# Small stages of image 0 in an order of their own

### What is the reference?

```python
# x is 8 images x 256 channels x 128 x 128, float32
xf = fftshift(fft2(x, norm='ortho'))
mag = abs(xf).mean(axis=1)
center = mag[:, h0:h0 + 7, w0:w0 + 7].reshape(B, 49)
params = relu(center @ w1 + b1) @ w2 + b2
kern = _aniso_kernels(params)          # arctan2, exp: 7x7 for each image, normalised
filt = conv(concat([xf.real, xf.imag]), kern, zero padding)
out_f = complex(einsum('bchw,oc->bohw', real_f, wr), einsum('bchw,oc->bohw', imag_f, wr))
return ifft2(ifftshift(out_f), norm='ortho').real + x
```

### Which lines change?

For image 0 alone the small stages get a list of slots of their own (`FIRST`); the lists of all other images keep their values under the name `LATER`. In `FIRST` the small stages lie in slots 0 to 27 where they lay in 0 to 57, the angles and the scale tables ahead of some of the spectrum's other stages, and gamma's 24 terms in six calls right at the corner parts. Image 1's groups get other slots, and a mix is given out one half at a time. The queue of loads takes residual tiles 0 to 7 ahead of image 1's groups 5 to 7, and mix tiles 4 and 5 ahead of residual tiles 8 to 15.

```diff
-AT_SPEC, AT_FREQ, AT_HID, AT_PAR, AT_EPS, AT_EPST, AT_TAB, AT_WKN, AT_KN, AT_KAP = 3, 4, 9, 12, 19, 20, 24, 28, 29, 32
-AT_BT = {0: 0, 5: 1, 8: 2, 11: 3}
-AT_BM = {1: 0, 6: 1, 10: 2, 14: 3}
-AT_INIT = {34: 0, 38: 1, 42: 2, 46: 3}
+LATER = dict(spec=3, freq=4, hid=9, par=12, eps=19, epst=20, tab=24, wkn=28, kn=29, kap=32,
+             bt={0: 0, 5: 1, 8: 2, 11: 3}, bm={1: 0, 6: 1, 10: 2, 14: 3}, init={34: 0, 38: 1, 42: 2, 46: 3},
+             pad={47: 0, 49: 1, 52: 2, 56: 3}, gt={49: 0, 50: 1, 53: 2, 57: 3},
+             total=5, mag=6, centre=7, rad=15, half=16, lam=18, expo=19, exp=21, norm=22, cmap=23)
...
-FIRST_RAW = {8: 0, 11: 1, 14: 2, 17: 3, 20: 4, 22: 5, 25: 6, 30: 7}
-FIRST_TURN = {12: 0, 14: 1, 17: 2, 20: 3, 22: 4, 24: 5, 27: 6, 33: 7}
-FIRST_MIX = {13: 0, 16: 1, 19: 2, 21: 3}
+FIRST = dict(spec=0, freq=1, hid=3, par=5, eps=13, epst=14, tab=11, wkn=15, kn=21, kap=16,
+             bt={2: 0, 6: 1, 8: 2, 10: 3}, bm={4: 0, 7: 1, 9: 2, 12: 3}, init={17: 0, 18: 1, 19: 2, 20: 3},
+             pad={23: 0, 24: 1, 25: 2, 26: 3}, gt={24: 0, 25: 1, 26: 2, 27: 3},
+             total=1, mag=1, centre=2, rad=6, half=6, lam=7, expo=7, exp=8, norm=8, cmap=9,
+             terms={15: [range(7)], 18: [range(7, 12)], 19: [range(12, 17)], 20: [range(17, 20), range(20, 23), range(23, 24)]})
+
+def slots_of(q):
+    return FIRST if q == 0 else LATER
+
+FIRST_RAW = {2: 0, 8: 1, 17: 2, 20: 3, 21: 4, 23: 5, 25: 6, 27: 7}
+FIRST_TURN = {12: 0, 14: 1, 18: 2, 21: 3, 22: 4, 24: 5, 26: 6, 28: 7}
+FIRST_MIX = {0: (0, 0), 1: (0, 1), 7: (1, 0), 10: (1, 1), 18: (2, 0), 19: (2, 1), 22: (3, 0), 24: (3, 1)}
...
                 load_front(1, g)
                 if g == 4:
                     load_mix(XS)
-            for t in range(RS):
+                    for t in range(RS // 2):
+                        load_res(t)
+            for t in range(XS + 1, 2 * XS):
+                load_mix(t)
+            for t in range(RS // 2, RS):
                 load_res(t)
             for t in range(TOTAL):
                 p, s = t // TILES, 2 * (t % TILES)
-                if 1 <= t and t + XS < TOTAL:
+                if XS <= t and t + XS < TOTAL:
                     load_mix(t + XS)
...
                     if s in FIRST_MIX:
-                        mix(FIRST_MIX[s], 0)
-                        mix(FIRST_MIX[s], 1)
+                        mix(*FIRST_MIX[s])
...
             def chain(q, s):
-                if s == AT_SPEC:
+                w = slots_of(q)
+                if s == w["spec"]:
                     bank_free("spec", q)
...
-                if s in AT_ROUND:
-                    gamma(k, s, AT_ROUND[s])
-                if s in AT_INIT:
-                    corner_part(k, AT_INIT[s])
+                if s in w["terms"]:
+                    for terms in w["terms"][s]:
+                        gamma(k, s, terms)
+                if s in w["init"]:
+                    corner_part(k, w["init"][s])
```

More of the change, by code:

```diff
@@ L99 @@
 TERM_SLOTS = [25, 26, 27, 27, 27, 28, 29, 30, 31, 31, 31, 32, 33, 35, 35, 35, 36, 37, 39, 39, 39, 40, 41, 43]
-AT_ROUND = {s: [i for i, at in enumerate(TERM_SLOTS) if at == s] for s in TERM_SLOTS}
+LATER["terms"] = {s: [[i for i, at in enumerate(TERM_SLOTS) if at == s]] for s in TERM_SLOTS}
 FLAT = [t for now in ROUNDS for t in now]
-AT_PAD = {47: 0, 49: 1, 52: 2, 56: 3}
-AT_GT = {49: 0, 50: 1, 53: 2, 57: 3}
-AT_TOTAL, AT_MAG, AT_CENTRE, AT_RAD, AT_HALF, AT_LAM, AT_EXPO, AT_EXP, AT_NORM, AT_CMAP = 5, 6, 7, 15, 16, 18, 19, 21, 22, 23
-FIRST_RAW = {8: 0, 11: 1, 14: 2, 17: 3, 20: 4, 22: 5, 25: 6, 30: 7}
-FIRST_TURN = {12: 0, 14: 1, 17: 2, 20: 3, 22: 4, 24: 5, 27: 6, 33: 7}
-FIRST_MIX = {13: 0, 16: 1, 19: 2, 21: 3}
+FIRST = dict(spec=0, freq=1, hid=3, par=5, eps=13, epst=14, tab=11, wkn=15, kn=21, kap=16,
[8 more added lines that the diff above has]
+FIRST_MIX = {0: (0, 0), 1: (0, 1), 7: (1, 0), 10: (1, 1), 18: (2, 0), 19: (2, 1), 22: (3, 0), 24: (3, 1)}
 def a_order():
@@ L117, in a_order @@
         q, f = p + 1, p + 2
+        w = slots_of(q)
         for s in range(SLOTS):
-            for at, name in ((AT_SPEC, "spec"), (AT_FREQ, "freq"), (AT_HID, "hid"), (AT_PAR, "par"), (AT_EPS, "eps"),
-                             (AT_EPST, "epst"), (AT_TAB, "tab"), (AT_WKN, "wkn"), (AT_KN, "kn"), (AT_KAP, "kap")):
-                if s == at:
+            for name in ("spec", "freq", "hid", "par", "eps", "epst", "tab", "wkn", "kn", "kap"):
+                if s == w[name]:
                     items.append((name, q, 0))
-            for at, name in ((AT_BT, "bt"), (AT_BM, "bm"), (AT_INIT, "init"), (AT_GT, "gt")):
-                if s in at:
-                    items.append((name, q, at[s]))
+            for name in ("bt", "bm", "init", "gt"):
+                if s in w[name]:
+                    items.append((name, q, w[name][s]))
             for at, name in ((AT_RAW, "raw"), (AT_TURN, "turn")):
@@ L541, in chain @@
                     last.then_inc(a_mm, 1)
-                if s == AT_FREQ:
+                if s == w["freq"]:
                     bank_free("freq", q)
@@ L547, in chain @@
                     last.then_inc(a_mm, 1)
-                if s in AT_BT:
-                    i = AT_BT[s]
+                if s in w["bt"]:
+                    i = w["bt"][s]
                     bank_free("bt", q, i)
@@ L555, in chain @@
                     last.then_inc(a_mm, 1)
-                if s in AT_BM:
-                    i = AT_BM[s]
+                if s in w["bm"]:
+                    i = w["bm"][s]
                     bank_free("bm", q, i)
@@ L564, in chain @@
                     last.then_inc(a_mm, 1)
-                if s == AT_HID:
+                if s == w["hid"]:
                     bank_free("hid", q)
@@ L570, in chain @@
                        start=False, stop=True).then_inc(a_mm, 1)
-                if s == AT_PAR:
+                if s == w["par"]:
                     bank_free("par", q)
@@ L575, in chain @@
                     mm(ps[:, A, 0:3], ones[0:1, :], b2_sb[:], start=False, stop=True).then_inc(a_mm, 1)
-                if s == AT_EPS:
+                if s == w["eps"]:
                     bank_free("eps", q)
@@ L581, in chain @@
                     last.then_inc(a_mm, 1)
-                if s == AT_EPST:
+                if s == w["epst"]:
                     bank_free("epst", q)
@@ L587, in chain @@
                     last.then_inc(a_mm, 1)
-                if s == AT_TAB:
+                if s == w["tab"]:
                     bank_free("tab", q)
@@ L596, in chain @@
                     last.then_inc(a_mm, 1)
-                if s == AT_WKN:
+                if s == w["wkn"]:
                     bank_free("wkn", q)
@@ L604, in chain @@
                     last.then_inc(a_mm, 1)
-                if s == AT_KN:
+                if s == w["kn"]:
                     bank_free("kn", q)
@@ L609, in chain @@
                     last.then_inc(a_mm, 1)
-                if s == AT_KAP:
+                if s == w["kap"]:
                     bank_free("kap", q)
@@ L613, in chain @@
                     mm(ps[0:49, A, 0:C], cmap[:], eps_t[:], start=True, stop=True).then_inc(a_mm, 1)
-                if s in AT_INIT:
-                    i = AT_INIT[s]
+                if s in w["init"]:
+                    i = w["init"][s]
                     bank_free("init", q, i)
@@ L619, in chain @@
                     last.then_inc(a_mm, 1)
-                if s in AT_GT:
-                    v = AT_GT[s]
+                if s in w["gt"]:
+                    v = w["gt"][s]
                     bank_free("gt", q, v)
@@ L715, in chain @@
                     copy(bmix[:, 512 * i:512 * i + width], ps[:, A, 0:width]).then_inc(a_read, 1)
-                if s == AT_SPEC:
+                if s == w["spec"]:
                     bank_full("spec", q)
                     copy(raw[:], ps[:, A, :]).then_inc(a_read, 1)
-                if s == AT_FREQ:
+                if s == w["freq"]:
                     bank_full("freq", q)
                     nc.scalar.activation(power[:], ps[0:32 + CENTRE_PAIRS, A, 0:C], ACT.Square).then_inc(a_read, 1)
-                if s == AT_MAG:
+                if s == w["mag"]:
                     act.wait_ge(power_set, q + 1)
@@ L725, in chain @@
                                          scale=(1.0 / (P * C)) ** 2).then_inc(mag_set, 1)
-                if s == AT_RAD:
+                if s == w["rad"]:
                     act.wait_ge(rsq_set, q + 1)
                     nc.scalar.activation(pc[:, 14:15], pc[:, 13:14], ACT.Sqrt).then_inc(rad_set, 1)
-                if s == AT_LAM:
+                if s == w["lam"]:
                     act.wait_ge(hsq_set, q + 1)
@@ L732, in chain @@
                     nc.scalar.activation(pc[:, 27:28], pc[:, 2:3], ACT.Exp).then_inc(lam_set, 1)
-                if s == AT_EXP:
+                if s == w["exp"]:
                     act.wait_ge(expo_set, q + 1)
                     nc.scalar.activation(g4[:], g3[:], ACT.Exp, scale=-1.0).then_inc(exp_set, 1)
```

(45 more changed lines are left out.)

### Where does the old version spend its time?

One profiled execution on the slowest core, in us unless ns is written; L12 is line 12 of the kernel. 1 busy time (PEld: TensorE's weight loads), 2 busy tenths in 40 slices (PEclk: granted clock), 3 DMA queues, 4 the chain that ended last, 5 costly groups with the idle time before them and its releaser, 6 DMA issues.

```text
span 1750.3 us, 35889 instructions
## 1 busy us (share of the span) xinstructions
PE 1676.9 (96%) x14658; PEld 1214.8 (69%) x14658; DVE 1024.9 (59%) x2205; ACT 596.8 (34%) x1017; POOL 758.4 (43%) x516
## 2 busy tenths in 40 slices
PE   4787999999999999999999999999999999999995
PEld 1345777777777777777777777777777777777774
DVE  0044776457754587456764577646774478655553
ACT  1333333333333332433333333333324333332221
POOL 0002445544445544434544443454544355555555
PEclk8988999999999999999999999999999999999998
DMA  9991999888898998979989889988889777788863
GB/s 369 374 402 53 337 345 348 310 312 316 325 381 285 318 335 335 358 277 343 353 309 337 303 314 353 360 304 309 328 324 364 258 258 253 267 286 301 304 236 132
DMA packets 149580, 541.51 MB, mean 309 GB/s; under 512 B 17394, under 2 KB 17657, under 8 KB 149418
## 3 DMA queue, kind: packets, MB, share of 16 engines
q1 hardware_dynamic: 112554, 404.99, 65.0%
q0 software_dynamic: 36864, 134.23, 19.4%
HBM read 404.94 MB, written 134.22 MB: 308 GB/s over the span
## 4 chain that ended last, share of the span: by engine, by line
PE 92%; SPq 2%; ACT 2%; DMA 2%; issue 1%; DVE 1%; POOL 1%; DVEq 0%; POOLq 0%
PE ps L463 52%; PE ps L492 8%; PE ps L513 8%; PE ps L480 7%; PE ps L425 5%; PE ps L562 3%; PE ps L452 1%; SPq L351 1%; PE ps L618 1%; DMA xn<-in_xn 1%; PE ps L436 1%; PE ps L627 1%; PE ps L554 1%; SPq L377 1%; POOL res L403 1%
## 5 line engine op out<-in xcount | busy, mean ns | idle before, releaser
L403 POOL TENSOR_TENSOR res<-res,zs 128x1024 f32<-128x1024 f32 x256 | 611.5, 2389 | 903.0 <-DVE res L979 608.9
L463 PE MATMUL ps<-wrt_sb,xc 128*128 128x256 f32 x4096 | 971.7, 386 | 0.0
L463 PEld LDWEIGHTS ps<-wrt_sb,xc 128*128 128x128 f32 x4096 | 755.2, 191 | 169.3 <-issue 65.7
L665 ACT ACTIVATE zs<-ps 128x512 f32<-128x512 f32 x512 | 305.5, 597 | 686.2 <-PE ps L463 684.6
L979 DVE TENSOR_TENSOR res<-res,ps 128x512 f32<-128x512 f32 x512 | 317.2, 681 | 378.0 <-PE ps L513 378.0
L966 DVE SCALAR_TENSOR_TENSOR zs<-zs,wt,ps 128x256 f32<-128x256 f32 x1024 | 412.3, 474 | 205.5 <-PE ps L492 204.8
L406 POOL DMA_DIRECT2D out<-res x256 | 146.7, 573 | 80.8 <-POOL res L403 69.5
L513 PEld LDWEIGHTS ps<-comb_sb,turned 32*128 32x128 f32 x4096 | 127.5, 188 | 45.2 <-issue 45.2
L513 PE MATMUL ps<-comb_sb,turned 32*128 32x128 f32 x4096 | 152.0, 285 | 2.8 <-DVE res L979 2.8
L492 PE MATMUL ps<-dsb,expand_sb 8*128 8x256 f32 x2048 | 146.6, 400 | 4.8 <-issue 3.3
L665 ACT ACTIVATE dsb<-ps 128x512 f32<-128x512 f32 x144 | 86.0, 597 | 160.0 <-PE ps L480 103.6
(11 more groups left out here) (123 smaller groups left out, 668.1 us busy)
## 6 DMA issues: line engine op xcount, KB each, us to landing
xc<-in_xc SPq DMA_DIRECT2D x256, 512.0 KB, 5.1
res<-in_xm SPq DMA_DIRECT2D x256, 512.0 KB, 6.4
out<-res POOLq DMA_DIRECT2D x256, 512.0 KB, 7.0
xn<-in_xn SPq DMA_DIRECT2D x224, 512.0 KB, 8.6
res<-in_xn SPq DMA_DIRECT2D x32, 512.0 KB, 13.9
fold_sb<-in_fold SPq DMA_DIRECT2D x1, 448.0 KB
spread_m_sb<-in_spread_m SPq DMA_DIRECT2D x1, 448.0 KB
comb_sb<-in_comb SPq DMA_DIRECT2D x1, 256.0 KB
```

The source lines that it names most:

```text
L403: nc.gpsimd.tensor_tensor(v, v, zs[:, t % ZS, :, :], ALU.add).then_inc(r_add, 1)
L463: last = mm(ps[:, pair, C * i:C * (i + 1)], xc[:, t % XS, h, P * n:P * (n + 1)], wrt_sb[:, h, :], start=(h == 0), stop=(h == CH - 1))
L665: return nc.scalar.activation(o, i, ACT.Copy)
```

### How long did it take before?

| | |
|---|---|
| time, median of 3 runs | 1754.94 us |
| the profiled execution: time, span | 1752.07 us, 1750.3 us |
| TensorE busy, over the span | 1676.9 us (96%) |
| VectorE / ScalarE / GpSimd busy | 59% / 34% / 43% |
| data moved, mean rate | 541.51 MB, 309 GB/s |
| chain that ended last, share of TensorE | 92% |

### What was predicted before the run?

TensorE was taken to bound the main stage, whose start waits for image 0's serial chain of small stages. Sum: 17 - 3 (corner parts) + 3 (warm spreads, small gaps) = 17 us off 1754.94, or 1738 us, range 1730 to 1749.

### What happened to the run time?

The edit saved 0.54% of the run time.

The changed kernel takes 1743.72 us (median of 7 runs, 1742.95 to 1745.13); the kernel before, timed beside it, 1753.44 us (7 runs). The ratio is 0.9946, 95% interval 0.9932 to 0.9959: about 9.5 us faster. The span of the profiled execution fell from 1750.3 to 1741.7 us, by 8.6 us.

What follows compares the result with a forecast made beforehand.

Steps and rivals of the forecast that it cites:

- The end moves with the start of the main stage: Main stage, 300 to 1000 us: TensorE busy 699.23 of 700 us, work unchanged, so an earlier start brings an earlier end.
- 17 us can be had between 110 and 140 us: Ahead of the first gamma spread: TensorE's 11.8 us idle plus about 5.4 us lost to the slow clock can be recovered.
- 3 charged to the corner parts: Image 0's gamma: TensorE, in order, still stands a few microseconds at each corner part; 3 us taken off the gain.
- Small gaps before 75 us give some back: TensorE ahead of 75 us: small gaps, together with warm spreads, give some 3 us back.
- The estimates for the chain: Image 0's small stages: scale tables near 82 us, the end of gamma near 103 us, by the chain's own step durations.
- 5.4 us more is lost to the slow clock and can be had: TensorE, 110 to 140 us: granted clock of 0.83, 0.70 and 0.50 loses about 5.4 us beyond idle time, counted as recoverable.
- 1 us at the spreads: First gamma spread, 2.07 us before: about 1 us less at full clock.
- The slower case: Image 1's groups 6 and 7 land after 130 us, spread past 145 us, time about 1762 us; chance of slower 0.06.

### Why was the prediction right, and where its sum was wrong?

The direction and the range (1730 to 1749 us) held; the centre, 1738 us, was too low, since the forecast gain was 17 us and the measured one 9.7 by the medians. Ratios against the kernel before put it at 0.54% (0.41 to 0.68%), so "faster by over 0.5%", to which the forecast gave 0.80, came true by little.

**The main cause.** The change makes the kernel faster because TensorE, whose work sets the time, comes to the first gamma spread of image 0, which opens the main stage, at 129.81 us where it came at 139.50. From 55 us to that spread it idles 10.37 us instead of 17.92, and the same work keeps it busy 64.44 us instead of 66.58, as less of it runs at the low clock: 7.55 + 2.14 = 9.69 us. Before, the spread had to wait for the serial chain of the small stages (it stood 9.85 us behind the end of gamma, with TensorE half idle); now it stands 19.66 us behind it, with TensorE at work on image 1's groups. Both the new order of the small stages and the new slots of image 1's groups have a part in this: with the small stages in the new order but image 1's groups and mixes in their old slots, the way from image 0's last projection to the spread fell by 4.9 us of the change's 9.6, and the kernel took 1749.10 us. The new slots without the new order were not tried. The load order has no part that shows: with the old one put back the time was 1742.67 us.

**"The end moves with the start of the main stage":** right to about 1 us here. In the two profiled executions the spread came 9.69 us and the end 8.6 us earlier; from 300 to 1000 us TensorE is equally busy (699.08 of 700 us, 699.23 before). The stretch from the spread to the end took 1610.5 to 1616.1 us in the eight kernels' profiled executions, so a gain of a few microseconds ahead of the spread can be hidden in one execution. That the median time fell by 9.72 us, so near to 9.69, is chance.

**"17 us can be had between 110 and 140 us", its idle part:** right. Of the 11.8 us that TensorE idled from 110 us to the spread, 2.4 are left (0.26 from 110 to 120 us, 2.15 from there to 129.81), so 9.4 us were saved; the forecast had 11.8 less 3 charged to the corner parts, 8.8.

**"Small gaps before 75 us give some back", about 2 us:** right for that stretch, where 2.35 us were saved. But the forecast put the stretch behind it at nothing, and there the table's chain, pulled forward, has too little of TensorE's work beside it: idle time from 75 to 95 us rose from 0.64 to 3.73 us and from 95 to 110 us from 0.41 to 1.54. These 4.2 us of new holes are the largest error of the sum; ahead of 110 us the change loses 1.9 us, where the forecast counted a gain. The estimates for the chain, scale tables near 82 us and gamma's end near 103, were also early: they came at 86.31 and 110.15 us.

**"5.4 us more is lost to the slow clock and can be had":** the loss was there, but not to be had whole, and this is the second error. In another order, with image 1's groups 2 to 7 moved ahead, the clock read 1.00 all the way and the same products kept TensorE busy for 61.65 us from image 0's last projection to the spread; the kernel before needs 6.1 us more for them and the changed kernel still 4.1 us more. From 55 us on only 2.14 us came back. The clock no longer falls from 110 to 130 us (it reads 1.00), but it falls in the new holes instead, to 0.78 from 70 to 75 us and 0.67 from 95 to 100, where one corner product took 2.08 us and the next of its shape 1.13. With zeros multiplied in those waits the clock read 1.00 there and the way to the spread was 2.9 us shorter. With the groups moved ahead into the same waits the way was 5.5 us shorter and the kernel took 1737.40 us: the missing part of the gain was there to be had, but not in this order. The Trainium skill's page "TensorE: Matmul & The Clock Gate" says in its part on the HAM clock gate that the clock has only two levels, 1.2 and 2.4 GHz, and follows how busy the array was; the two corner products, a factor of 1.8 apart, agree with that (a reading like 0.78 is then a stretch that has both levels in it). In the main stage the busy share of these rows does not tell when the clock falls: it read 0.83 from 206 to 216 us of the changed kernel, with TensorE busy in all of the 30 us from 186 us on.

**"1 us at the spreads":** came true for the first one, which took 1.17 us where it had taken 2.07, but the clock fell again right behind it: eight products there took 3.78 us where they had taken 1.99, and 16 mix products 79 us behind the spread 5.41 for 3.72.

**The slower case,** with image 1's last groups loaded late, did not come: TensorE waited for no load between 55 us and the spread. Even a queue that stood still from 90 to 100 us, in the run with the old load order, showed no cost in the time.

**What stays open:** without 17 of gamma's 24 terms for image 0 the kernel before has a way to the spread that is 2.6 us shorter, and yet took 1751.52 us, 0.7 us less than the 1752.21 us timed beside it (interval from 3.0 us less to 1.4 us more). In its profiled execution the stretch behind the spread took 5.3 us longer than in that of the kernel before; how much of this is the missing terms and how much the scatter of the runs was not told apart. Nor is it shown what decides where the clock falls in the main stage.

### What carries over to other kernels?

When a serial chain is pulled forward, ask for each stretch what the engine that sets the time has to do beside it: filler moved behind the chain closes the holes there and opens new ones in front. Count the same work twice, at the clock before and at the clock that the new holes will leave; here new holes took 4.2 us of the forecast gain and the clock 3.3. An account of idle and busy time from a fixed event to the first instruction of the main stage explains when the main stage starts (9.69 us earlier); compare the stretch behind it too, which gave 1.1 us back here and up to 5.3 us in another run.

### What did the runs show of the hardware that was not expected?

Short holes bring a slow clock that costs about 40% of their length again. On its way to the first spread the changed kernel has 10.37 us of waits, none over 1.66 us, and needs 4.1 us more for its products than the same products took at a clock of 1.00 throughout. TensorE was busy 3.95 of 5 us from 95 to 100 us, after waits of 1.66, 0.72 and 1.11 us, and its clock read 0.67 there; products of zeros in seven waits, 4.9 us of useless work, brought the first spread 2.9 us nearer (73.27 for 76.16 us from image 0's last projection, one execution each).

The clock also fell where TensorE had no hole in the trace: from 206 to 216 us it read 0.83 with TensorE busy in all 10 us, and 16 mix products took 5.41 us where the kernel before, at 1.00, took 3.72. Such places differ between executions, and so did the stretch behind the spread (1610.5 to 1616.1 us).
